# Start of the attention stage: order of ScalarE's copies, place of the bias row, and how the ones reach the key stacks

## The diff under test

ScalarE copies the text's values out of PSUM after, and no longer ahead of, the copies of batch 0's Q and K. VectorE adds the bias row at the start of step 2 in place of step 1. The ones in the K stacks are no longer set by three GpSimd memsets; VectorE sets a small row of ones, and three DMAs of SyncE spread it into the stacks once the mixing phase is done; TensorE waits for them where it waited for the memsets.

```diff
+    ones_row = sb("ones_row", [NPARTS, S], BF16)
...
     def sync(sp):
+
+        guard_mix(sp)
+        sp.wait_ge(s["ones_set"], 1)
+        for i in range(STACKS):
+            sp.dma_start(k_st[i][SR:SR + NPARTS], ones_row[:].unsqueeze(1).broadcast_to([NPARTS, NH, S])).then_inc(s["ones_in"], 16)
...
@@ scalar, step @@
                 round_xt(act, b)
             if b := turn.batch(3):
                 move_maxima(b)
-            if turn.is_step(1):
-                act.wait_ge(s["v_txt_ps"], 1)
-                act.activation(v_txt.rearrange("p t d -> p (t d)"), k.psum[:, 6:8].rearrange("p b c -> p (b c)"),
-                               ACT.Copy).then_inc(s["v_txt_out"], 1)
...
             if b := turn.batch(1):
                 leave_qk(b)
+            if turn.is_step(1):
+                act.wait_ge(s["v_txt_ps"], 1)
+                act.activation(v_txt.rearrange("p t d -> p (t d)"), k.psum[:, 6:8].rearrange("p b c -> p (b c)"),
+                               ACT.Copy).then_inc(s["v_txt_out"], 1)
...
     def vector(dve):
+        dve.memset(ones_row[:], 1.0).then_inc(s["ones_set"], 1)
         for i in range(2):
             dve.memset(v_aug[i][:, :, :, HD:], 1.0).then_inc(s["ones_set"], 1)
...
@@ vector, step @@
-            if turn.is_step(1):
+            if turn.is_step(2):
                 dve.wait_ge(s["b_ps"], 1)
                 dve.tensor_tensor(k.rows[:, ATT_BO], k.rows[:, ATT_BO], k.psum[:, 3, 0:D], ALU.add).then_inc(s["b_out"], 1)
...
@@ tensor, scores_transposed @@
                 if b.n == 0:
-                    pe.wait_ge(s["ones_set"], 2 + STACKS)
+                    pe.wait_ge(s["ones_set"], 3)
+                    pe.wait_ge(s["ones_in"], 16 * STACKS)
...
     def gpsimd(pool):
         guard_mix(pool)
-        def set_ones():
-            pool.wait_ge(s["rn_ready"], 2)
-
-            for i in range(STACKS):
-                pool.memset(k_st[i][SR:SR + NPARTS], 1.0).then_inc(s["ones_set"], 1)
-            pool.wait_ge(s["ones_set"], 2 + STACKS)
-
...
-            if turn.is_step(1):
-                set_ones()
```

More of the change, by code:

```diff
@@ L768, in attend @@
              "txt_spread head_set seen keep_done ctx_ps ctx_u_done o1_ps rsum_ready ctxn_ready ctxT_ps ctxT_hi ctxT_lo o_ps hb_ready "
-             "ones_set st_ready mv_ready ve_ready rstd_ready rn_ready").split()
+             "ones_set ones_in st_ready mv_ready ve_ready rstd_ready rn_ready").split()
     s = {n: sem("att_" + n) for n in names}
```

## The computation

```python
h = _L0_tok_ref(x, ...)                       # mixing, 16 x 256 x 256
h = jnp.concatenate([h, txt], axis=1)         # 16 x 288 x 256
h = h + _L0_attn_ref(_layernorm(h, axis=-1), ...)
h = h + _L0_ffn_ref(_layernorm(h, axis=-1), ...)
...
q = split_heads(x @ Wq + bq)
k = split_heads(x @ Wk + bk)
v = split_heads(x @ Wv + bv)
scores = jnp.einsum('bhqd,bhkd->bhqk', q, k) / math.sqrt(hd)
...
probs = jax.nn.softmax(scores, axis=-1)
ctx = jnp.einsum('bhqk,bhkd->bhqd', probs, v)
return ctx @ Wo + bo
```

## The kernel as it stood

| | before |
|---|---|
| median of 3 runs | 862.91 us (861.87 to 865.98) |
| profiled execution | 866.74 us, span of the trace 865.0 us |
| PE busy | 761.1 us (88%) |
| DVE busy | 577.9 us (67%) |
| ACT busy | 397.5 us (46%) |
| POOL busy | 386.9 us (45%) |
| stack DMAs (`q_st<-parts`, `k_st<-parts`) | 96 each, 144 KB, 2.6 us from issue to landing |

### One profiled run, no edit

How to read it: one execution, slowest core, us unless ns; L and a number is a source line. 1 busy time by engine, 2 the same in 40 slices (tenths; PEclk the granted TensorE clock), 3 DMA queues, 4 the chain that set the end, 5 groups by cost and what they waited for, 6 DMA issues and landing times.

```text
span 865.0 us, 17548 instructions
## 1 busy us (share of the span) xinstructions
PE 761.1 (88%) x6744; PEld 615.5 (71%) x6744; DVE 577.9 (67%) x1051; ACT 397.5 (46%) x779; POOL 386.9 (45%) x619
## 2 busy tenths in 40 slices
PE   2489999947799999999999999998799999999994
PEld 2378888836566777776677777665478888888894
DVE  6958988943677776777877777775256555665642
ACT  5624444424256655555665555554443233333330
POOL 3458999976265543445554444543432012222200
PEclk9699999967699999999999999999799999999998
DMA  7322222103333222223332222330000000000000
GB/s 257 117 61 63 73 63 60 38 1 107 96 91 89 76 64 85 59 83 91 90 85 68 72 79 63 91 91 2 2 1 26 25 18 8 25 25 25 25 25 25
DMA packets 49267, 52.91 MB, mean 61 GB/s; under 512 B 6040, under 2 KB 46752, under 8 KB 49184
## 3 DMA queue, kind: packets, MB, share of 16 engines
q1 hardware_dynamic: 48368, 51.35, 20.2%
q10 hardware_dynamic: 816, 0.44, 0.2%
HBM read 17.78 MB, written 5.24 MB: 27 GB/s over the span
## 4 chain that ended last, share of the span: by engine, by line
PE 65%; POOL 13%; DVE 11%; issue 6%; ACT 2%; DMA 1%; DVEq 0%; SPq 0%; POOLq 0%; ACTq 0%
PE psum L109 12%; PE psum L111 11%; PE psum L110 11%; PE psum L1268 3%; PE psum L1258 3%; PE psum L1257 3%; PE psum L1223 3%; PE psum L1128 3%; POOL y_lo L714 2%; POOL zg L705 2%; POOL xtb L701 2%; PE psum L1218 2%; PE psum L1146 2%; DVE ff_g_hi L1503 2%; PE psum L1209 2%
## 5 line engine op out<-in xcount | busy, mean ns | idle before, releaser
L1358 POOL TENSOR_SCALAR_AFFINE_SELECT prob<-prob 128x256 f32<-128x256 f32 x256 | 129.6, 527 | 133.2 <-ACT prob L925 131.1
L925 ACT ACTIVATE prob<-psum 128x448 f32<-128x448 f32 x256 | 118.3, 550 | 29.5 <-PE psum L1258 29.4
L1477 ACT ACTIVATE ff_g<-psum,b_gelu 128x512 f32<-128x512 f32 x72 | 49.7, 690 | 130.2 <-PE psum L111 129.0
L1503 DVE TENSOR_SCALAR ff_g_hi<-ff_g 128x512 fp32r<-128x512 f32 x72 | 44.4, 617 | 79.1 <-ACT ff_g L1477 79.1
L1045 DVE TENSOR_REDUCE nmax<-psum 128x4 f32<-128x1024 f32 x64 | 78.1, 1221 | 18.1 <-PE psum L1223 18.0
L109 PE MATMUL psum<-w_dn_hi,ff_g_hi 128*128 128x256 f32 x288 | 81.5, 283 | 8.4 <-DVE ff_g_lo L1505 8.4
L110 PE MATMUL psum<-w_dn_lo,ff_g_hi 128*128 128x256 f32 x288 | 80.4, 279 | 0.0
L111 PE MATMUL psum<-w_dn_hi,ff_g_lo 128*128 128x256 f32 x288 | 80.2, 279 | 0.0
L1443 POOL TENSOR_SCALAR ff_ve<-ff_mv 128x4 f32<-128x4 f32 x9 | 2.5, 281 | 151.8 <-DVE ff_mv L1409 151.7
L1258 PE MATMUL psum<-q_st,k_st 99*128 99x288 bf16 x256 | 65.7, 288 | 0.0
L109 PEld LDWEIGHTS psum<-w_dn_hi,ff_g_hi 128*128 128x128 f32 x288 | 54.2, 188 | 15.1 <-DVE ff_g_lo L1505 12.3
(11 more groups left out here) (225 smaller groups left out, 2230.1 us busy)
## 6 DMA issues: line engine op xcount, KB each, us to landing
q_st<-parts SPq DMA_DIRECT2D x96, 144.0 KB, 2.6
k_st<-parts SPq DMA_DIRECT2D x96, 144.0 KB, 2.6
x_raw<-in_x SPq DMA_DIRECT2D x16, 256.0 KB, 2.6
xt_raw<-in_xt SPq DMA_DIRECT2D x16, 256.0 KB, 2.7
out_h<-ff_out SPq DMA_DIRECT2D x16, 256.0 KB, 2.3
v_rep<-v_txt_dram SPq DMA_DIRECT2D x16, 128.0 KB
fold_up<-in_w_exp SPq DMA_DIRECT2D x1, 1028.0 KB, 10.1
fold_dn<-in_w_con SPq DMA_DIRECT2D x1, 1024.0 KB, 5.6
```

Of the source, the lines that this page charges most:

```text
L925: act.activation(prob[:, i % HSLOTS], k.psum[:, SCORE_BANKS[i % 3], 0:W_KT1 + S], ACT.Exp).then_inc(s["exp_done"], 1)
L1358: pool.affine_select(out=v, in_=v, compare_op=ALU.is_ge, fill=0.0, base=0, pattern=[[0, 2], [1, P]], channel_multiplier=-1).then_inc(s["se ...
L1477: act.activation(g[:, c % 2], k.psum[:, UB[c % 2]], ACT.Gelu, bias=k.b_gelu[:, c:c + 1]).then_inc(s["g_ready"], 1)
L1503: dve.tensor_scalar(g_hi[:, c % 2], g[:, c % 2], 1.0, None, ALU.mult).then_inc(s["g_hi"], 1)
```

## A guess before measuring

At attention's start short chains, not throughput, were taken to bound the kernel. First scores 4.3 to 5.0 us sooner, all behind shifting alike, the memsets giving nothing: 862.9 - 4.7 = 858.2 us, 8 times in 10 between 856.2 and 860.4.

## Measured

The kernel needs nearly the same time, 0.44% less.

The changed kernel takes 858.79 us (median of 6 runs, 857.36 to 860.74) against 862.91 us before: 4.1 us less, a ratio of 0.9956 with a 95% interval of 0.9943 to 0.9968. By the ratio that is 0.44%, just short of the 0.5% at which the prediction divides its chances; 0.5% lies inside the interval. Both profiled executions were long ones: 866.74 us before (span 865.0), above every timed run of that kernel, and 860.74 us after (span 859.0), the longest of its six.

The account below looks back on a forecast made before the run.

Parts of the forecast that it names:

- the 0.5% at which the prediction divides its chances: Whole kernel: faster by over 0.5% with chance 0.58, within 0.5% with 0.37, slower by over 0.5% with 0.05.
- The two chains: Attention's start: batch 0's first part out 4.6 us sooner, batch 1's normalising 4.25 us sooner; both release the first scores.
- The clock stays high, up to 1 us: Before the first scores: TensorE pauses half a microsecond, not almost five, so its clock probably stays high, worth up to 1 us.
- SyncE's twelve DMA issues for the stacks, 7.8 us, and a landing 2.6 us later: After batch 0's first part: issues until 211.05, last landing at 213.65, hardly ahead of the scores; with the change 209.05.
- All behind shifts alike: After attention's start: scores start 4.3 to 5.0 us sooner, near 209.5, and everything behind them shifts by the same.
- The memsets had slack: GpSimd before attention: removing the 12.31 us of memsets gives nothing; three DMA issues replace them while SyncE is idle.
- The size of the sum: Whole kernel: 4.7 us less, 862.9 to 858.2 us, from first scores 4.3 to 5.0 us sooner.
- The way to a slower end that the prediction named: Dense stretch behind attention's start: without its rest TensorE's clock falls later, costing 10 us at most, about 868 us.

## Review

### Why the prediction was right, and where its sizes were off

**The main cause.** The first scores of attention wait for two chains: batch 0's Q and K parts in their stacks, and batch 1's normalised input turned and projected. Each engine takes its instructions in program order, so a wait also holds work that does not need it. ScalarE's early wait for the text's values held batch 0's Q and K, and with them the normalising of batch 1 that follows in its order; VectorE's early wait for the bias row held batch 1's statistics, which that normalising needs too. Moving both waits back brings 863.07 us to 858.01 us, with GpSimd's memsets left as they were. Moving ScalarE's copy alone gave 864.67 us: normalising still stood behind the bias row, 15.6 us after batch 0's first Q matmul against 14.2 before. Moving the bias row alone gave 864.26 us: normalising still stood behind the text's values, at 12.6 us. With both moved it starts at 8.7 us. The gain belongs to neither part; it is there only when both are done.

**The two chains.** The prediction had batch 0's first part 4.6 us sooner and batch 1's normalising 4.25 us sooner. That was right in mechanism. In the trace the first part starts 5.6 us sooner and normalising 5.5 us sooner. Some 1.2 us of that is not the change's: TensorE's granted clock rose from 1.2 to 2.4 GHz 3.3 us after batch 0's first Q matmul in this execution and 5.9 us after it in the profiled execution of before, which ended the text projection 1.2 us sooner. The kernel with both moves and the memsets kept shows the early rise too (3.0 us), the kernel with the bias row moved alone the late one (5.9 us), and up to that early rise these two run the same instructions on every engine. Less the 1.2 us, 4.4 and 4.3 us are left, close to the forecast.

**The clock stays high, up to 1 us.** Right in direction, too small in size. TensorE's pause before it turns batch 1 fell from 4.72 to 0.36 us, and the granted clock between the bias row and the first scores went from 0.73 to 1.00. Windows before (first) and after, columns as busy time of PE, PEld, DVE, ACT, POOL, then granted clock, DMA share and GB/s. The first line of each shows the early rise, the second the stretch from the bias row to the first scores:

```profile
190.00:196.50 6.50, 6.02 (x25) 6.05 (x26) 0.00 (x0) 0.00 (x0) 0.75 (x4) 0.50 0.01 3
...
201.20:214.00 12.80, 7.25 (x40) 7.02 (x40) 6.39 (x13) 6.04 (x12) 11.15 (x7) 0.73 0.61 179
```

```profile
190.00:196.50 6.50, 5.92 (x34) 5.96 (x35) 0.00 (x0) 1.81 (x5) 2.09 (x8) 0.70 0.09 15
...
201.20:208.00 6.80, 4.78 (x38) 4.46 (x37) 1.95 (x7) 3.14 (x7) 0.45 (x2) 1.00 0.82 246
```

From the turning of batch 1 to the end of its Q and K copies it took 8.2 us before and 6.5 us after, 1.7 us less. About half of that was worth having: Q and K of batch 1 had left PSUM at 206.80, but the scores waited for the stacks until 207.61.

**SyncE's twelve DMA issues for the stacks, 7.8 us, and a landing 2.6 us later.** The times are right, 7.8 and 2.77 us, but the sum counted the landing from the end of the last issue. The trace counts it from that issue's start: 204.84 to 207.61 after, and before 210.46 plus 2.5, which is 212.96 and not 213.65. So before the change this chain ended 1.2 us ahead of the scores' start at 214.19, and not hardly ahead of it; it binds now because the other one gained more. The Trainium skill, "DMA: Bandwidth & Descriptors", section "Issuing engines are not separate DMA queues", calls the time to initiate a DMA usually small beside the DMA itself. A single issue here, 0.60 us against 2.77 us to its landing, does not contradict that; twelve in a row cost nearly three times that landing.

**All behind shifts alike.** So it was in these two traces: from VectorE's first row maximum to the end of the span it is 650.2 us before and 650.7 us after. That is in part luck. With one of the three changes alone, or with both moves and the memsets kept, the same stretch took 646.7 to 650.9 us; the last section says where that comes from.

**The memsets had slack.** Right for the kernel before: with the ones by DMA alone it took 862.71 us, the same as before within the interval.

**The size of the sum.** 4.7 us were forecast and 4.1 us measured (2.8 to 4.9 us by the interval), so the time, 858.79 us, lies in the range, but at 0.44% it stays on the near side of the 0.5% which the prediction thought it more likely to cross than not. The sum is not off in one direction. At the first scores the forecast of 4.3 to 5.0 us was too small: 6.6 us in the trace, 5.4 without the clock's earlier rise. Carried whole to the end it was too large: the two spans differ by 6.0 us, 4.8 without that rise, and the rest to the measured 4.1 us was not traced to a place. That the two misses nearly cancel is luck. The kernel with both moves and the memsets kept showed 5.1 us, in an interval that overlaps. The way to a slower end that the prediction named, a clock that falls later for want of rest, did not appear: in the 24 us behind the first scores the granted clock was 0.73 and then 0.70, against 0.73 and 0.69 before, and the late fall described below is in the profile of before too.

### What to carry to other kernels

Where two waits hold the same work, moving one of them back can measure as nothing, or a little worse (here by 0.16% and 0.19%), and each half then looks like a failed idea: read both chains from the trace, and move both before judging. On an engine that runs in program order, look for an instruction that waits long for something nobody needs soon (here 12.3 us on ScalarE and 14.1 us on VectorE) and put it behind the work that is ready. A large busy item on an engine with slack, here 12.3 us of memsets, is not worth removing for its own sake; but look again once the chains beside it are shorter: with both waits moved, one of VectorE's casts beside the memsets took 1.86 us in place of 0.76.

### What the hardware showed beyond that

The granted clock differs from one execution to the next where the instructions are the same. In the steady part of attention, which ends at about 635 us, nearly three quarters into the span, VectorE's residual additions go from first to last in 370.4 us before, and in 367.1 us with only the ones set by DMA. Before, then with only the ones changed:

```profile
L1032 DVE TENSOR_TENSOR h_all<-psum,h_all x16: 691/692/692, 264.8 to 635.2; 128x512 f32<-128x512 f32 x16
```

```profile
L1039 DVE TENSOR_TENSOR h_all<-psum,h_all x16: 691/692/693, 262.6 to 629.7; 128x512 f32<-128x512 f32 x16
```

Near attention's end the windows show lower clocks in the first (0.91 and 0.68) than in the second (1.00 and 0.88), again before and then with only the ones changed:

```profile
580.00:600.00 20.00, 18.28 (x198) 13.42 (x202) 10.29 (x21) 9.33 (x21) 6.18 (x16) 0.91 0.01 3
...
610.00:620.00 10.00, 8.09 (x75) 5.14 (x74) 1.65 (x3) 5.37 (x13) 3.27 (x8) 0.68 0.01 2
```

```profile
578.00:598.00 20.00, 18.20 (x222) 13.07 (x222) 10.85 (x20) 10.05 (x22) 7.71 (x18) 1.00 0.01 3
...
608.00:618.00 10.00, 8.78 (x105) 5.15 (x104) 0.89 (x2) 7.10 (x17) 4.98 (x13) 0.88 0.01 2
```

Those 3.3 us are nearly as large as the whole gain. The six traces fall into two groups: 370.4 to 370.7 us at a mean clock of 0.98 over this part (before, the whole change, the bias row moved alone), and 367.1 to 367.4 us at 1.00 (the text copy moved alone, both moves with the memsets kept, the ones alone). So the group does not follow the change. Without this part the spans are 494.6 us before, 488.3 with the whole change and 487.9 with both moves and the memsets kept, against 494.5 with the text copy moved alone and 493.8 with the bias row moved alone; the ones alone have 492.3, with batch 0's first Q matmul 1.6 us earlier in that execution. The timed runs leave no trace, so how many of them had the longer part is not known. A difference of two spans says little here; the time from one event to another inside the same stage, and several timed runs, say more.
